# Attention's linear part as one matrix per batch, in a post-LayerNorm block with a mixture of experts

### What does this kernel compute?

```python
qkv = x @ qkv_w.T + qkv_b                      # split into q, k, v by head
k = layernorm(k, kn_g, kn_b); v = layernorm(v, vn_g, vn_b)     # over 8 channels
kv = einsum('bhqd,bhqe->bhde', k, v) / Q * temperature + attn_bias
att = einsum('bhqd,bhde->bhqe', q, kv) + x     # heads joined again
h = gelu(att @ p1_w.T + p1_b)
x = layernorm(x + h @ p2_w.T + p2_b + x)
comb = top-6 experts of each token, from the top 4 of 8 groups, sigmoid router
routed = einsum('eti,ehi,te->th', silu(x eg_w) * (x eu_w), ed_w, comb)
x = layernorm(x + routed + shared(x))
```

### What was edited?

Per batch, q is no longer formed. Since att = q kvm + x and q = W_q x + b_q, the product of the masked matrix kvm with W_q, plus the identity, is one 128x128 matrix (`fold_q`, `make_map`), and times the first projection it is another (`mix`). `project_1` multiplies that one by x; the constant parts go through two more columns into GELU's bias (`mix_b`). `q_proj`, `attend`, `add_x` and the splits of q, k, att and kvm are gone. k now takes its gain and offset before the product with v (rows `gk_row`, `bk_row`), so `k_t_v` needs one product instead of k against v and ones against v. `k_t_v`, `fold_q` and `mix` multiply plain fp32 operands, with no split into parts. The mixed matrix is split and used in three fp32r matmuls. The places of the steps move by one to three, setup work of the masks moves, and the projection weights arrive in four transfers instead of one. Cut to its core:

```diff
-    WARM = (32, 16, 10, 7, 3, 22, 6, 9)
+    WARM = (30, 4, 2, 3, 7, 3, 22, 6, 9)
...
-            turn_weights=(1, AMID), kv_proj_0=(2, AMID), kv_proj_1=(2, AMID), q_proj=(3, AMID),
-            k_t_v=(12, AMID), turn_y=(13, BEHIND), attend=(15, AMID), project_1=(17, BEHIND),
-            residual_1=(20, BEHIND), project_2=(20, BEHIND), turn_cen=(21, AMID),
-            turn_xn=(25, BEHIND), router=(27, BEHIND))
-
-        PE_FIRST_AT = dict(
-            PE_AT, turn_weights=(2, AMID), q_proj=(3, BEHIND))
+            turn_weights=(1, AMID), kv_proj_0=(2, AMID), kv_proj_1=(2, AMID),
+            k_t_v=(11, AMID), fold_q=(12, BEHIND), mix=(13, BEHIND), turn_y=(13, AMID),
+            project_1=(14, BEHIND),
+            residual_1=(17, BEHIND), project_2=(17, BEHIND), turn_cen=(19, AMID),
+            turn_xn=(23, BEHIND), router=(25, BEHIND))
...
+            square_kv_1=(2, BEHIND), take_y=(4, BEHIND), split_mix=(14, AHEAD),
+            square_y=(14, BEHIND), gelu=(15, AHEAD), take_cen=(18, BEHIND),
...
+            normalise_kv_0=(8, BEHIND), normalise_kv_1=(9, BEHIND), shift_k_1=(10, AHEAD),
+            make_kvm=(11, BEHIND), make_map=(13, AHEAD), rest_mix=(14, AMID),
+            split_ffn=(15, BEHIND),
...
             def load_x(n):
-                wait(sp, s["att"], n)
+                wait(sp, s["xlo"], n)
...
-            sp.dma_start(proj_f, proj).then_inc(s_proj, 16)
+            sp.dma_start(proj_f[:, W_KV], proj[:, KO:KO + 2 * C]).then_inc(s_proj[0], 16)
             sp.dma_start(xt[:, :], x_t[0, :, :]).then_inc(s_x, 16)
+            sp.dma_start(proj_f[:, 2 * C:PW], proj[:, P2O:P2O + C + E]).then_inc(s_proj[1], 16)
...
-            def q_proj(n):
-                wait(pe, s["comb"], n)
-                w = slice(QO, QO + C)
-                three(A[2][:, :], proj_hi[:, w], proj_lo[:, w], x_hi[:, :], x_lo[:, :])\
-                    .then_inc(s["qp"], 1)
-
             def k_t_v(n):
 
-                pe.wait_ge(s["knhi"], 2 * n + 2)
-                pe.wait_ge(s["knlo"], 2 * n + 2)
-
+                pe.wait_ge(s["knk"], 2 * n + 2)
+                pe.wait_ge(s["knv"], 2 * n + 2)
                 for t in range(NT):
-                    for part in (K_HI, K_LO):
-                        pe.matmul(A[0][:, 0:2 * C + 2], kn[:, t, part], kn[:, t, ONES.start:V.stop],
-                                  start=(t == 0 and part == K_HI),
-                                  stop=(t == NT - 1 and part == K_LO))
-                for t in range(NT):
-                    last = pe.matmul(A[1][:, 0:2 * C], ones_r[:, :], kn[:, t, V],
+                    last = pe.matmul(A[0][:, 0:C + 2], kn[:, t, K], kn[:, t, ONES.start:V.stop],
                                      start=(t == 0), stop=(t == NT - 1))
                 last.then_inc(s["ktv"], 1)
 
-            def attend(n):
-                for name in ("kvmhi", "kvmlo", "qhi", "qlo"):
-                    pe.wait_ge(s[name], n + 1)
-                three(A[1][:, :], kvm_hi[:, :], kvm_lo[:, :], q_hi[:, :], q_lo[:, :])\
-                    .then_inc(s["attp"], 1)
+            def fold_q(n):
+                pe.wait_ge(s["kvm"], n + 1)
+                pe.matmul(A[1][:, 0:P + 2], kvm[:, :], w_q[:, :], start=True, stop=True)\
+                    .then_inc(s["fold"], 1)
+
+            def mix(n):
+                pe.wait_ge(s["map"], n + 1)
+                pe.matmul(A[0][:, 0:P], att_map[:, 0:P], w_1[:, :], start=True, stop=True)
+                pe.matmul(A[0][:, P:P + 2], w_1[:, :], att_map[:, P:P + 2], start=True, stop=True)\
+                    .then_inc(s["mix"], 1)
 
             def project_1(n):
-                pe.wait_ge(s["atthi"], n + 1)
-                pe.wait_ge(s["attlo"], n + 1)
-                wait(pe, s["zcopy"], n - 1)
-                w = slice(P1O, P1O + C)
-                three(A[2][:, :], proj_hi[:, w], proj_lo[:, w], att_hi[:, :], att_lo[:, :])\
+                pe.wait_ge(s["mixhi"], n + 1)
+                pe.wait_ge(s["mixlo"], n + 1)
+                three(A[1][:, :], mix_hi[:, :], mix_lo[:, :], x_hi[:, :], x_lo[:, :])\
                     .then_inc(s["p1p"], 1)
...
+            pe.wait_ge(s_wq, 16)
+            pe.wait_ge(s_mat, 2)
+            pe.transpose(up_ps[0][:, 0:P], wq_t, ident).then_inc(s_turned, 1)
+            pe.wait_ge(s_diag, 2)
+            pe.matmul(up_ps[1][:, 0:2 * P], ones_f[:, :], diag, start=True, stop=True)\
+                .then_inc(s_krow, 1)
             pe.wait_ge(s_phi, 2)
-            pe.wait_ge(s_plo, 2)
-            pe.wait_ge(s_b2c, 1)
-            q_proj(0)
             keep_warm(WARM[0])
-            pe.wait_ge(s_const, 1)
             k_t_v(0)
             keep_warm(WARM[1])
-            attend(0)
+            pe.wait_ge(s_fold, 1)
+            fold_q(0)
             keep_warm(WARM[2])
+            pe.wait_ge(s_w1, 16)
+            mix(0)
+            keep_warm(WARM[3])
...
             project_1(0)
+            pe.wait_ge(s_const, 1)
             residual_1(0)
...
+            def split_mix(n):
+                act.wait_ge(s["mix"], n + 1)
+                act.copy(mix_hi[:, :], A[0][:, 0:P])
+                act.activation(mix_b[:, :], A[0][:, P:P + 1], ACT.Identity, bias=b_1)\
+                    .then_inc(s["mixhi"], 1)
 
             def gelu(n):
                 act.wait_ge(s["p1p"], n + 1)
-                act.activation(ffn, A[2][:, :], ACT.Gelu, bias=b_1).then_inc(s["ffn"], 1)
+                act.activation(ffn, ffn, ACT.Gelu, bias=mix_b[:, :]).then_inc(s["ffn"], 1)
...
+            def part(half, which):
+
+                return A[half][:, :].rearrange("p (t a c) -> p t a c", t=2, a=2)[:, :, which, :]
+
             def normalise_kv(n, half):
                 dve.wait_ge(s_newton, roots_done(2 * n))
-                view = kv[half].rearrange("p t (g d) -> p (t g) d", d=HD)
-                r = rs[:, 4 * half * NH:4 * (half + 1) * NH].unsqueeze(2)
-                dve.tensor_tensor(view, view, r.to_broadcast([P, 4 * NH, HD]), ALU.mult)\
-                    .then_inc(s["kn"], 1)
-
-            def rest_kn(n, half):
-                dve.wait_ge(s["knhi"], 2 * n + half + 1)
-                dve.tensor_tensor(kn_part(half, 1), halves(half), kn_part(half, 0), ALU.subtract)\
-                    .then_inc(s["knlo"], 1)
-
-            def scale_ktv(n):
+                t = slice(2 * half, 2 * half + 2)
+                r = rs[:, 4 * half * NH:4 * (half + 1) * NH]\
+                    .rearrange("p (t a h) -> p t a h", t=2, a=2)
+                k = part(half, 0).rearrange("p t (h d) -> p t h d", d=HD)
+                dve.tensor_tensor(k, k, r[:, :, 0, :].unsqueeze(3).to_broadcast([P, 2, NH, HD]),
+                                  ALU.mult).then_inc(s["kr"], 1)
+                dve.tensor_tensor(kn[:, t, V].rearrange("p t (h d) -> p t h d", d=HD),
+                                  part(half, 1).rearrange("p t (h d) -> p t h d", d=HD),
+                                  r[:, :, 1, :].unsqueeze(3).to_broadcast([P, 2, NH, HD]),
+                                  ALU.mult).then_inc(s["knv"], 1)
+                dve.wait_ge(s["kr"], 2 * n + half + 1)
+                dve.tensor_tensor(part(half, 0), part(half, 0),
+                                  gk_row.unsqueeze(1).to_broadcast([P, 2, C]), ALU.mult)\
+                    .then_inc(s["kg"], 1)
+
+            def shift_k(n, half):
+                dve.wait_ge(s["kg"], 2 * n + half + 1)
+                dve.tensor_tensor(kn[:, 2 * half:2 * half + 2, K], part(half, 0),
+                                  bk_row.unsqueeze(1).to_broadcast([P, 2, C]), ALU.add)\
+                    .then_inc(s["knk"], 1)
+
+            def make_kvm(n):
 
                 dve.wait_ge(s["ktv"], n + 1)
                 dve.tensor_copy(k_tot[:, :], A[0][:, 0:1]).then_inc(s["ktot"], 1)
-                dve.tensor_tensor(by_k[:, :, :],
-                                  A[0][:, 2:2 * C + 2].rearrange("p (a c) -> p a c", a=2),
-                                  m_kv[:, :].unsqueeze(1).to_broadcast([P, 2, C]), ALU.mult)\
+                dve.tensor_tensor(A[0][:, 2:C + 2], A[0][:, 2:C + 2], m_g[:, :], ALU.mult)\
                     .then_inc(s["kt1"], 1)
-                dve.tensor_tensor(by_v[:, :, :],
-                                  A[1][:, 0:2 * C].rearrange("p (a c) -> p a c", a=2),
-                                  m_v[:, :].unsqueeze(1).to_broadcast([P, 2, C]), ALU.mult)\
-                    .then_inc(s["kt2"], 1)
                 dve.wait_ge(s["ktot"], n + 1)
-                dve.scalar_tensor_tensor(w1[:, :], m_k[:, :], k_tot[:, :], m_1[:, :], ALU.mult,
-                                         ALU.add).then_inc(s["kt3"], 1)
-
-            def add_ktv(n):
-
+                dve.scalar_tensor_tensor(w1[:, :], m_o[:, :], k_tot[:, :], m_b[:, :], ALU.mult,
+                                         ALU.add).then_inc(s["kt2"], 1)
                 dve.wait_ge(s["kt1"], n + 1)
-                dve.tensor_tensor(w2[:, :], by_k[:, 0, :], by_k[:, 1, :], ALU.add)\
```

(209 more changed lines are left out.)

92 lines of the change are left out of this document (29 added, 63 removed).

### What did one profiled run look like?

How to read it: one execution, slowest core, us unless ns; L and a number is a source line. 1 busy time by engine, 2 the same in 40 slices (tenths; PEclk the granted TensorE clock), 3 DMA queues, 4 the chain that set the end, 5 groups by cost and what they waited for, 6 DMA issues and landing times.

```text
span 683.9 us, 11325 instructions
## 1 busy us (share of the span) xinstructions
PE 663.6 (97%) x3049; PEld 543.8 (80%) x3049; DVE 552.8 (81%) x1261; ACT 423.1 (62%) x867; POOL 461.1 (67%) x279
## 2 busy tenths in 40 slices
PE   6997999999999999999999999999999999999995
PEld 5776888888888888878888888878888888888883
DVE  5898976998779977889779977889769987786675
ACT  4355576556766576556765667565775567655663
POOL 4656777576665857657676776657775766677782
PEclk7999999999999999999999999999999999999998
DMA  6420000000010000100000000100001000000000
GB/s 221 145 84 1 1 16 1 1 1 2 0 32 1 1 0 1 33 0 0 0 31 0 0 0 0 32 1 0 0 0 32 0 0 0 16 1 0 1 17 15
DMA packets 7156, 11.88 MB, mean 17 GB/s; under 512 B 576, under 2 KB 4672, under 8 KB 7104
## 3 DMA queue, kind: packets, MB, share of 16 engines
q1 hardware_dynamic: 6816, 11.04, 5.0%
q10 hardware_dynamic: 288, 0.30, 0.2%
HBM read 9.25 MB, written 2.10 MB: 17 GB/s over the span
## 4 chain that ended last, share of the span: by engine, by line
PE 90%; DVE 6%; issue 1%; ACT 1%; DMA 1%; DVEq 0%; SPq 0%; ACTq 0%
PE y_ps L331 9%; PE y_ps L329 9%; PE y_ps L330 9%; PE gate_ps L330 8%; PE gate_ps L329 8%; PE up_ps L329 8%; PE gate_ps L331 8%; PE up_ps L331 8%; PE up_ps L330 8%; PE a_ps L329 2%; PE a_ps L330 2%; PE a_ps L331 2%; PE a_ps L404 1%; DMA xt<-x_t_in 1%; DVE work L1207 1%
## 5 line engine op out<-in xcount | busy, mean ns | idle before, releaser
L804 POOL TENSOR_TENSOR work<-work,comb 128x512 f32<-128x512 f32 x255 | 428.3, 1684 | 186.2 <-DVE work L874 182.3
L586 ACT ACTIVATE work<-gate_ps 128x512 f32<-128x512 f32 x248 | 149.0, 601 | 161.0 <-PE gate_ps L331 159.7
L874 DVE TENSOR_TENSOR work<-work,up_ps 128x512 f32<-128x512 f32 x248 | 169.4, 683 | 81.0 <-ACT work L586 76.9
L889 DVE TENSOR_TENSOR hid_lo<-work,hid_hi 128x512 fp32r<-128x512 f32 x264 | 194.6, 737 | 0.1
L596 ACT CAST hid_hi<-work 128x512 fp32r<-128x512 f32 x264 | 162.9, 617 | 1.8 <-DVE work L883 1.7
L329 PE MATMUL y_ps<-hid_hi,moe_hi 128*128 128x512 f32 x264 | 105.2, 399 | 0.5 <-DVE hid_lo L889 0.3
L331 PE MATMUL y_ps<-hid_hi,moe_lo 128*128 128x512 f32 x264 | 104.3, 395 | 0.0
L330 PE MATMUL y_ps<-hid_lo,moe_hi 128*128 128x512 f32 x264 | 103.2, 391 | 0.0
L329 PE MATMUL gate_ps<-xn_hi,moe_hi 128*128 128x512 f32 x248 | 99.3, 400 | 0.0
L330 PE MATMUL gate_ps<-xn_lo,moe_hi 128*128 128x512 f32 x248 | 98.5, 397 | 0.0
L329 PE MATMUL up_ps<-xn_hi,moe_hi 128*128 128x512 f32 x248 | 98.1, 396 | 0.0
(11 more groups left out here) (183 smaller groups left out, 835.1 us busy)
## 6 DMA issues: line engine op xcount, KB each, us to landing
work<-moe_w_in SPq DMA_DIRECT2D x9, 704.0 KB, 4.2
xt<-x_t_in SPq DMA_DIRECT2D x8, 256.0 KB, 2.7
out<-z_out SPq DMA_DIRECT2D x8, 256.0 KB, 2.2
shared<-proj_in SPq DMA_DIRECT2D x1, 352.0 KB, 3.0
row<-rows_in ACTq DMA_DIRECT2D x1, 288.0 KB, 6.2
col<-cols_in ACTq DMA_DIRECT2D x1, 7.0 KB, 3.2
```

The costliest lines, as they stand in the source:

```text
L586: act.activation(silu[step % S], banks(side, step)[0][:, :], ACT.Silu)\
L804: pool.tensor_tensor(hid[k], hid[k], comb[:, :], ALU.mult).then_inc(s_scaled, 1)
L874: dve.tensor_tensor(hid[slot(side, step)], silu[step % S], banks(side, step)[1][:, :], ALU.mult).then_inc(s_prod, 1)
L889: dve.tensor_tensor(hid_lo[step % S][:, :], hid[k], hid_hi[k][:, :], ALU.subtract)\
```

### What were the times without the change?

| quantity | value |
|---|---|
| time, median of 3 runs | 684.38 us |
| the profiled execution, its own time | 685.71 us |
| its span in the profile | 683.9 us |
| mean granted TensorE clock | 0.987 of full |
| PE busy | 663.6 us (97%) |
| DVE busy | 552.8 us (81%) |
| POOL busy | 461.1 us (67%) |
| ACT busy | 423.1 us (62%) |
| chain that ended last, by engine | PE 90%, DVE 6% |

### What happened to the run time?

New time over old: 1.0085, so slower.

The kernel after takes 689.89 us, the median of four runs (689.37 to 690.65), beside 684.33 us before: a ratio of 1.0085 with a 95% interval of 1.0067 to 1.0102. The profiled execution took 690.65 us, with a span of 688.9 us.

A forecast was written before the change was run, and what follows sets the result against it. TensorE, busy 97% of the span, was taken to bound the kernel. From 684.4 us, 7.5 us for the seven interleaved attentions and 5.5 us for the start came off, giving 671.4 us, range 666 to 677.

The forecast's parts named there:

- The matmul work saved: Interleaved attentions, TensorE: 2.76 us of matmuls out, about 1.25 us of fp32 products in, net 1.5 us per batch.
- The 0.18 us of the forecast: Time of each new fp32 product of about 128 columns, from twelve records of the first fills in 1.10 us.
- What the closer steps take back: New TensorE wait before the new projection for the mixed matrix's low part, made on VectorE: 0.4 us per batch.
- the 1.1 us left: Gain per interleaved attention after the new wait, 1.1 us; times seven given as 7.5 us.
- The prediction's own way to the other side: Fp32 products add 1.4 us, waits 1.5 us per batch, weight splitting returns the start: near 687 us; chance of slower 0.04.
- The start: First attention, mostly VectorE: about 7.5 us leave the chain, added round trips take some 2 back, 5.5 us kept.
- The first centre copy: First attention: the centre copies, 2.32 us, were to leave the chain, as part of about 7.5 us.

### Why was the prediction wrong?

The prediction was 671.4 us, 13 us faster; the kernel became 5.6 us slower. The main cause: the change doesn't only remove matmuls, it also sets the dependent steps of the interleaved attention closer together (three steps from the key-value product to the first projection, where there were five), and TensorE then waits between them for VectorE and ScalarE. With the same matmuls and the same SBUF addresses, putting these steps back to their old places took the kernel from 686.68 to 675.64 us (ratios 1.0031 and 0.9867 to the kernel before): 11.0 us. (GELU's tile and the PSUM banks of one expert step went back with them and weren't tried apart; 8.6 us are late starts of the first projection, the fold and the key-value product.) The second cause lies in no engine's work: the new tensors moved the inputs and hidden values of all expert products by 32 bytes within a block of 64, and undoing that with an unused tensor took 689.89 to 686.68 us, 3.2 us. Against them the new algebra, with the steps in their old places and the unused tensor, is worth 9.0 us (684.60 to 675.64). The three are differences from one measured kernel to the next, so their sum of +5.2 us, beside +5.6 measured, is no evidence of its own.

The matmul work saved was put at 1.5 us in each of seven batches. This was somewhat high: the starts of the matmuls give 2.83 us before and 1.50 after, and the longer gaps behind the new products take back 0.26 us, so about 1.1 us; with the steps in their old places a batch is 1.2 us shorter than before (538.8 against 547.2 us over seven). An fp32 product of 128 or 130 columns takes 0.22 to 0.25 us at a granted clock of 1.00. The 0.18 us of the forecast came from twelve records in a stretch of 1.10 us, of which two only reached into it and two were another product's; the fills in it start 0.11 us apart, two records to a product.

What the closer steps take back was put at 0.4 us per batch, one wait ahead of the first projection. This is the step that failed. (Seven times the 1.1 us left is also 7.7 and not 7.5 us.) That very wait was foreseen to the tenth (TensorE stood still for 0.43 us), but it was the only one priced. The fold waits too, 0.63 us in the first interleaved attention, because VectorE's operations for `kvm` come late: one of them (line 968; others of its shape take 0.28 us) took 1.11 us and ended 0.14 us after an operation of GpSimd. It takes 1.11 to 1.13 us in all seven interleaved attentions, with the steps in their old places too, but there nothing waits for it: the spacing decides. And GELU with its two table loads (3.25 us on ScalarE) had been placed ahead of a step's SiLU. When the wait at the projection alone was taken out, the time stayed (686.07 against 686.68 us) and a wait for SiLU appeared two steps later. Waits in one chain can't be priced one by one; together they are worth 11.0 us, 1.6 us per batch. The prediction's own way to the other side had 1.5 us per batch of them in it, as an unlikely sum; its terms (1.5 us saved, 1.4 and 1.5 lost per batch) end near 694 us and not at the 687 it gave.

That the same matmuls would run slower was in no term of the sum. In the kernel before, untouched but for 32 unused bytes per partition, the time went from 684.71 to 690.56 us, and the mean time from one 512-column matmul to the next from 231.2 to 233.7 ns, close to the kernel after's 233.9. Which rule of addresses is behind it stays open: 64 unused bytes made the kernel before faster (684.60 to 681.40 us), and the same 32 bytes cost 5.9 us there, where undoing them gave 3.2 in the kernel after.

The start was to give 5.5 us, and the first expert batch came only 1.2 us earlier. The first centre copy was counted as 2.3 us of work that would leave the chain. It was a wait. The timeline of the kernel before:

```profile
18.06 6.67 POOL L807 TENSOR_TENSOR moe_lo<-work,moe_hi 128x1408 fp32r<-128x1408 f32 x2
...
18.97 2.41 DVE L1242 CAST centre<-centre_f 128x128 fp32r<-128x128 f32 x1
```

And the kernel after, in two stretches of the start:

```profile
3.21 0.23 DVE L1173 CAST centre<-centre_f 128x128 fp32r<-128x128 f32 x1 [3.21 <-POOL blocks L818]
...
10.78 3.18 POOL L782 TENSOR_TENSOR moe_lo<-work,moe_hi 128x1408 fp32r<-128x1408 f32 x1 [7.60 <-ACT moe_hi L722]
...
11.48 2.63 DVE L1200 TENSOR_TENSOR m<-blocks,row 128x128 f32<-128x128 f32 x1
...
14.63 0.28 DVE L1202 TENSOR_TENSOR m<-blocks,row 128x128 f32<-128x128 f32 x1
...
17.22 13.15 POOL L782 TENSOR_TENSOR moe_lo<-work,moe_hi 128x1408 fp32r<-128x1408 f32 x4 [3.26 <-ACT moe_hi L722]
...
24.18 0.29 DVE L965 TENSOR_TENSOR a_ps<-a_ps,m 128x128 f32<-128x128 f32 x1
24.38 2.83 DVE L968 SCALAR_TENSOR_TENSOR w<-m,k_tot 128x128 f32<-128x128 f32 x1
```

The same copy takes 0.23 us where GpSimd (POOL) is idle. Line 1200 ends at 14.11 us, 0.15 us after GpSimd's operation (13.96), and the like operation of line 1202 behind it takes 0.28 us. Line 968 took 2.83 us beside GpSimd, while line 965 just ahead of it, which has one operand in PSUM, took 0.29. So the copies went, and the mask with v's gain (line 1200, 2.63 us) and the mask weighted with the key sums (line 968, 2.83) took the hold in their place, both on the way to the fold. Beyond 0.28 us each that is 4.9 us, about what the start is short of its forecast (4.3). The Trainium skill, page "SBUF — State Buffer", section "SBUF: two separate sides", says that VectorE operations with two SBUF inputs (or in a two-port mode) and GpSimd take a shared port pair by an exclusive lock, held for a whole instruction. The trace agrees: 2.83 us with both tensors in SBUF against 0.29 us with one in PSUM.

### What carries over to other kernels?

When a change takes work off the bounding engine and also moves its dependent steps closer, price the two apart: here the work was worth 9.0 us and the closeness cost 11.0. Compare the interval of untouched instructions in both traces: if it moved, look at the addresses, and move one tensor by an unused one before blaming the change. A long VectorE operation beside a busy GpSimd may be a hold and not work, and moving it hands the hold to the next one.

### What did the runs show of the hardware that was not expected?

The rate of 512-column fp32r matmuls depends on where tensors lie in SBUF, at the same clock and instructions. In the two kernels whose normalised inputs, hidden values and following tensors start 32 bytes past a multiple of 64, the mean interval was 233.7 and 233.9 ns. With these tensors on multiples of 64 it was 230.2, 231.2, 231.8 and 232.0 ns, and with only the normalised inputs on one 232.8 ns. In time, a shift by 32 bytes cost 5.9 us and one by 64 gained 3.2 us in an otherwise unchanged kernel. What sets the values within these groups stays open: the shifts move operands of TensorE and tensors of the other engines together, and moving the normalised inputs alone changed the interval of all products, those that don't read them too.
